# Alternating six TensorE products between two PSUM banks, in a three-layer interaction network

### What is the reference?

```python
prev = x                                   # [1024, 39, 16]
for k in range(3):                         # w0: 39*39 x 128, w1 and w2: 128*39 x 128
    h = prev.shape[1]
    z = jnp.einsum('bmd,bhd->bdmh', x, prev).reshape(b, D, m * h)
    t = jnp.einsum('bdc,co->bdo', z, ws[k]) + bs[k]
    t = jnp.transpose(t, (0, 2, 1))
    norm = jnp.sqrt(jnp.sum(t * t, axis=(-2, -1), keepdims=True))
    t = t / norm
    logit.append(t)
    prev = t
return jnp.sum(jnp.concatenate(logit, axis=1), axis=-1)
```

### Which lines change?

The six products of a group were issued as three into the bank of DVE's chunk, then three into that of POOL's. They are now issued in turn, one for each bank. The operands, the number of products and of weight loads, the order of the three within a bank and the slots are as before. The wait for POOL's bank stands ahead of the second product of a group, where it stood ahead of the fourth; the bank of DVE's chunk is announced behind the fifth, where it was announced behind the third.

```diff
+                n = v * GROUPS + g
+                to, rows = [], []
                 for e in (DVE, POOL):
-                    rows = slice((2 * h + e) * 128, (2 * h + e + 1) * 128)
-                    n = v * GROUPS + g
+                    rows.append(slice((2 * h + e) * 128, (2 * h + e + 1) * 128))
                     slot = (EVEN_SLOT[n], n % ODD_SLOTS)[e]
-                    to = inner[e][slot][:, 0:w * UNITS]
-                    if e == DVE:
-                        used = max(m for m in range(-EVEN_SLOTS - 1, n) if EVEN_SLOT[m] == slot)
-                        if (used + 1) % GROUPS == 0:
-                            wait(pe, total_ready[DVE], i * PAIRS + (used + 1) // GROUPS)
-                        else:
-                            wait(pe, macs, macs_by(i, used))
-                    else:
-                        wait(pe, products_ready, i * PAIRS * GROUPS + n - ODD_SLOTS + 1)
-                    nc.tensor.matmul(to, ph[k][:, rows], high, start=True, stop=False)
-                    nc.tensor.matmul(to, ph[k][:, rows], low, start=False, stop=False)
-                    nc.tensor.matmul(to, pl[k][:, rows], high, start=False, stop=True).then_inc(inner_ready[e], 1)
+                    to.append(inner[e][slot][:, 0:w * UNITS])
+                slot = EVEN_SLOT[n]
+                used = max(m for m in range(-EVEN_SLOTS - 1, n) if EVEN_SLOT[m] == slot)
+                if (used + 1) % GROUPS == 0:
+                    wait(pe, total_ready[DVE], i * PAIRS + (used + 1) // GROUPS)
+                else:
+                    wait(pe, macs, macs_by(i, used))
+                nc.tensor.matmul(to[DVE], ph[k][:, rows[DVE]], high, start=True, stop=False)
+                wait(pe, products_ready, i * PAIRS * GROUPS + n - ODD_SLOTS + 1)
+                nc.tensor.matmul(to[POOL], ph[k][:, rows[POOL]], high, start=True, stop=False)
+                nc.tensor.matmul(to[DVE], ph[k][:, rows[DVE]], low, start=False, stop=False)
+                nc.tensor.matmul(to[POOL], ph[k][:, rows[POOL]], low, start=False, stop=False)
+                nc.tensor.matmul(to[DVE], pl[k][:, rows[DVE]], high, start=False, stop=True
+                                 ).then_inc(inner_ready[DVE], 1)
+                nc.tensor.matmul(to[POOL], pl[k][:, rows[POOL]], high, start=False, stop=True
+                                 ).then_inc(inner_ready[POOL], 1)
```

### What did one profiled run look like?

One profiled execution on the slowest core, in us unless ns is written; L12 is line 12 of the kernel. 1 busy time (PEld: TensorE's weight loads), 2 busy tenths in 40 slices (PEclk: granted clock), 3 DMA queues, 4 the chain that ended last, 5 costly groups with the idle time before them and its releaser, 6 DMA issues.

```text
span 2007.0 us, 34320 instructions
## 1 busy us (share of the span) xinstructions
PE 1968.5 (98%) x8576; PEld 1562.3 (78%) x8576; DVE 1748.4 (87%) x6061; ACT 1546.5 (77%) x5323; POOL 1636.9 (82%) x998
## 2 busy tenths in 40 slices
PE   4999999999999999999999999999999999999997
PEld 3777788777887777877778877778777788777786
DVE  4988998888988889988889888899888898888997
ACT  3877787777887777877778877778777788777786
POOL 3888888888888888888888888888888888888887
PEclk9999999999999999999999999999999999999999
DMA  8210011110111111111101111011111011110000
GB/s 217 55 41 22 23 42 42 40 39 6 42 42 40 41 21 25 41 42 40 38 7 42 42 40 41 20 26 42 42 40 38 7 42 42 40 42 5 4 5 2
DMA packets 56977, 73.63 MB, mean 37 GB/s; under 512 B 16953, under 2 KB 26794, under 8 KB 56778
## 3 DMA queue, kind: packets, MB, share of 16 engines
q1 hardware_dynamic: 54603, 70.60, 15.2%
q10 hardware_dynamic: 2175, 0.85, 0.2%
HBM read 69.86 MB, written 1.57 MB: 36 GB/s over the span
## 4 chain that ended last, share of the span: by engine, by line
PE 97%; POOL 1%; DMA 1%; DVE 0%; issue 0%; ACT 0%; ACTq 0%; POOLq 0%
PE inner L740 29%; PE inner L742 28%; PE inner L741 28%; PE acc L686 10%; PE acc L710 1%; PE norms L694 1%; DMA w0t<-w0b 1%; POOL wide L335 1%; POOL wide L346 0%; POOL wide L348 0%; ACTq L439 0%; POOL x L305 0%; ACT products L424 0%; DVE ssq L508 0%; DVE acc L531 0%
## 5 line engine op out<-in xcount | busy, mean ns | idle before, releaser
L424 ACT ACTIVATE products<-inner,xrow 128x128 f32<-128x128 f32 x4992 | 1424.0, 371 | 403.8 <-PE inner L742 399.1
L614 DVE SCALAR_TENSOR_TENSOR part<-inner,xrow,part 128x128 f32<-128x128 f32 x4608 | 1312.1, 344 | 164.4 <-PE inner L742 151.5
L740 PE MATMUL inner<-wh,ph 128*128 128x512 f32 (+1 forms) x2560 | 1089.9, 426 | 3.6 <-ACT ph L409 3.6
L335 POOL TENSOR_TENSOR wide<-wide,products 128x1024 f32<-128x1024 f32 (+1 forms) x384 | 887.1, 2310 | 196.7 <-ACT products L424 187.0
L742 PE MATMUL inner<-wh,pl 128*128 128x512 f32 (+1 forms) x2560 | 989.4, 386 | 0.0
L741 PE MATMUL inner<-wl,ph 128*128 128x512 f32 (+1 forms) x2560 | 988.3, 386 | 0.0
L740 PEld LDWEIGHTS inner<-wh,ph 128*128 128x128 f32 x2560 | 481.7, 188 | 137.1 <-DVE part L614 29.7
L741 PEld LDWEIGHTS inner<-wl,ph 128*128 128x128 f32 x2560 | 482.2, 188 | 133.4 <-issue 52.2
L742 PEld LDWEIGHTS inner<-wh,pl 128*128 128x128 f32 x2560 | 480.8, 188 | 92.8
L335 POOL TENSOR_TENSOR wide<-products 128x1024 f32<-128x1024 f32 x128 | 306.7, 2396 | 108.7 <-ACT products L424 108.5
L686 PE MATMUL acc<-x,w0s 117*128 117x512 f32 (+1 forms) x448 | 230.1, 597 | 20.9 <-DVE x L305 20.9
(11 more groups left out here) (37 smaller groups left out, 589.0 us busy)
## 6 DMA issues: line engine op xcount, KB each, us to landing
x<-x SPq DMA_DIRECT2D x62, 546.0 KB
x<-x SPq DMA_DIRECT2D x31, 468.0 KB
xa<-x SPq DMA_DIRECT2D x31, 234.0 KB
xrow<-xr SPq DMA_DIRECT2D x64, 78.0 KB, 3.7
ws<-w SPq DMA_DIRECT2D x8, 512.0 KB, 11.3
out<-outb SPq DMA_DIRECT2D x96, 16.0 KB, 1.4
x<-x SPq DMA_DIRECT2D x3, 312.0 KB
ws<-w SPq DMA_DIRECT2D x2, 448.0 KB, 14.3
```

The source lines that it names most:

```text
L335: nc.gpsimd.tensor_tensor(wide[:, 0:n], before, product_pair(v, q)[:, 0:n], ALU.add).then_inc(adds, 1)
L424: ins = nc.scalar.activation(products[:, n % PRODUCT_SLOTS, cols], inner[POOL][n % ODD_SLOTS][:, cols], ACT.Copy, scale=xrow[layer - 1][:, ...
L614: ins = nc.vector.scalar_tensor_tensor(to, source, scalar, sum_, ALU.mult, ALU.add)
L740: nc.tensor.matmul(to, ph[k][:, rows], high, start=True, stop=False)
```

### How long did it take before?

| | before |
|---|---|
| time, median of 3 runs | 2009.84 us (2009.45 to 2009.99) |
| the profiled execution's own time | 2008.78 us |
| its span | 2007.0 us |
| granted TensorE clock, mean | 0.996 |
| TensorE busy (PE) | 1968.5 us, 98% |
| TensorE weight loads (PEld, overlapping) | 1562.3 us, 78% |
| VectorE busy (DVE) | 1748.4 us, 87% |
| GpSimd busy (POOL) | 1636.9 us, 82% |
| ScalarE busy (ACT) | 1546.5 us, 77% |
| chain that ended last | PE 97%, all else 3% |

### Did it help?

New time over old: 1.0158, so slower.

| | before | after |
|---|---|---|
| time, median | 2009.64 us | 2041.72 us (2040.83 to 2042.17) |
| ratio | | 1.0158, 95% interval 1.0147 to 1.017 |
| the profiled execution's own time | 2008.78 us | 2040.83 us |
| its span | 2007.0 us | 2039.0 us |
| TensorE busy (PE) | 1968.5 us | 2001.3 us, 98% |

A forecast was written before the change was run, and what follows sets the result against it. The prediction took TensorE (busy 98% of the span) to bound the kernel. ScalarE's 36 us, VectorE's 6 us and 0 to 13 us from the undisturbed loop made about 45 us; forecast 2053 us, between 2022 and 2095, chance of slower 0.88.

The forecast's parts named there:

- alternating the banks saves TensorE nothing: TensorE's 128x512 products start every 0.227 us with or without a change of bank, so alternating removes no TensorE work.
- the slot's slack falls from 0.47 to 0.02 us: POOL's bank, two slots: claimed two products (0.45 us) earlier, leaving 0.02 of 0.47 us between ScalarE's release and the weight load.
- The case for "not slower": POOL's slot is needed only at the matmul, 0.22 us after its weight load: about 2010 us; chances 0.03 faster, 0.09 within 0.2%.
- ScalarE's work between banks costs 5 x 0.23 us a tile, 36 us: Squares, roots and roundings make ScalarE 0.23 us late; TensorE waits at about five places a tile, 31 tiles: 36 us.
- the undisturbed loop misses by 0 to 0.01 us a group, up to 13 us: In 1,280 groups without extra ScalarE work, POOL's slot may come 0 to 0.01 us late, adding 0 to 13 us.
- VectorE's lateness costs 0.2 us a tile at its slots, 6 us: VectorE's bank, three slots, is handed over 0.45 us later; about 0.2 us per tile lost where VectorE enters a full stretch late.

### Why was the prediction right, and where its sum was not?

**The main cause.** In the alternating order TensorE claims the PSUM slot of POOL's chunk two products (0.45 us) earlier in each group, and ScalarE, which goes round only two such slots, hasn't freed it at 13 of the 40 groups of a tile. Moving that wait alone, in the old order of products, gave 2033.63 us and so cost 24.7 us of the 32. The rest comes from VectorE, told of its bank 0.45 us later: that alone cost 18.1 us, and on top of the earlier claim 8.1 us; the other 10 us are hidden by the waits for ScalarE, which hold TensorE back ahead of the place where it waits for VectorE. Both moves together without alternating a single product gave 2041.74 us, the change 2041.72 us.

**That alternating the banks saves TensorE nothing: right.** Read from product starts of 0.227 us with and without a change of bank. The equal times of the alternating kernel and of the old order with both moves (2041.72 and 2041.74 us) show that it costs nothing either.

**That the slot's slack falls from 0.47 to 0.02 us: right for the undisturbed loop.** Slack is the time from ScalarE's release of a slot to the weight load that takes it again. It was read from the trace of before: ScalarE frees a bank at 1002.46, the load that takes it again starts at 1002.93. With the wait one product (0.227 us) earlier the ratio was 1.0003 (0.9994 to 1.0012), with two it was 1.0126. With ScalarE 55 ns faster in each of the four activations of a bank, all waits for it went and the time fell from 2041.72 to 2022.31 us, though the products alternated.

**The case for "not slower", that the slot is needed only at the matmul and not at its weight load 0.22 us ahead: wrong, but not without effect.** By it the time would have stayed at 2010 us. The load itself waits for ScalarE: in group 8 of one tile of the trace after, the load for POOL's first product starts at 983.74 instead of 983.45. Part of its delay is made up: that load is 0.29 us late, the next product but 0.18. Over 28 tiles the loads of groups 0, 3 and 8 are 0.20 to 0.33 us late, the products behind them 0.09 to 0.22, each time 0.11 us less. So about half of the 0.22 us lead is there to swallow delays at these groups. The Trainium skill, page TensorE: Matmul & The Clock Gate, section "Architectural detail: the array is 16× 32×32, not 1× 128×128", says that TensorE's queue can pull a weight load ahead of matmuls in flight. By that the trace agrees: an undisturbed load starts one product (0.22 us) ahead of its matmul, 1016.15 for the one at 1016.37, and the load of a product with an unmet wait doesn't start.

**That ScalarE's work between banks costs 5 x 0.23 us a tile, 36 us: right in kind, wrong in count and size.** This is the step that failed, and it is what put the sum of about 45 us over the measured 32.1. (2010 and 45 make 2055 us; the forecast was 2053.) ScalarE's extra work costs time at three places in a tile, not five: 0.102 us at group 3, behind a copy of 0.62 us for layer 0; about 0.19 at group 8 and 0.160 at group 29, each behind a square of 0.71 to 0.74 us. That is 0.45 us a tile or 14 us. The places behind the shorter roundings of half a bank (0.47 to 0.49 us) lost 0.035 us at most. The costliest place, group 0 with 0.205 us or 6 us in all, was not among those counted: there ScalarE does nothing extra, but the group before has three fields instead of four and takes 1.07 us instead of 1.36. So the term measured 20 us, and it came that near only because the place left out made up for a part of those counted too many. The trace of before would have told. The slack of all groups can be read there (mean of 28 tiles, us):

| group | slack before | two products of that group | shift less slack | group longer after |
|---|---|---|---|---|
| 0 | 0.18 | 0.45 | 0.27 | 0.205 |
| 3 | 0.29 | 0.45 | 0.17 | 0.102 |
| 8 | 0.19 | 0.45 | 0.26 | 0.19 (without the norms) |
| 29 (three fields) | 0.11 | 0.35 | 0.24 | 0.160 |
| the nine small ones | 0.47 to 0.49 | 0.45 | below 0 | 0.02 to 0.03 each |

Each of the four loses about 0.07 us less than the shift exceeds its slack. With the claim only one product earlier the excess is 0.06 us at most, and almost nothing was lost (2009.54 us against 2009.17). Group 0 in the trace of before:

```profile
1017.84 1.95 ACT L424 ACTIVATE products<-inner,xrow 128x128 f32<-128x128 f32 x7 [0.21 <-PE inner L742]
...
1019.17 0.19 PEld L740 LDWEIGHTS inner<-wh,ph 128*128 128x128 f32 x1
1019.40 0.39 PE L740 MATMUL inner<-wh,ph 128*128 128x512 f32 x1
```

ScalarE frees the slot at 1018.99 (1017.84 + 1.15, its first four activations) and the load that takes it starts at 1019.17, 0.18 us later and not 0.47.

**That the undisturbed loop misses by 0 to 0.01 us a group, up to 13 us: right.** Nine groups a tile take about 0.026 us longer each, 0.236 together or 7 us. They grow alike (0.20 us) when only the wait for POOL's slot is moved, and not (0.01 us) when only VectorE is told late or when ScalarE is faster, so they are ScalarE's too.

**That VectorE's lateness costs 0.2 us a tile at its slots, 6 us: the size was near, the place was wrong.** The waits for VectorE's slots stayed what they were (27.8 us, 115 times, against 28.2 us, 117 times). It came at the small matmul for the norms behind group 8, which must have VectorE's sum of squares: its wait grew from 0.11 to 0.22 us a tile, 3.6 us more than before. (With the earlier claim alone that wait was gone; therefore the late news costs 8.1 us on top of it.) That is small only because TensorE is held up by ScalarE ahead of it; with the late news alone it grew by 0.45 us a tile. And the slots are next in line: with VectorE told late and the norms moved one group later, 10.9 of 18.1 us stayed, most of it at the slot of group 10.

**What stays open.** Why the products of a group stay 4 ns apart from their usual distance after a load that is only 0.04 us late was not tested, and neither was what part of a load's delay can be made up: the 0.07 to 0.11 us are read from the traces.

### What carries over to other kernels?

Interleaving two accumulation chains over two banks was free for TensorE here, where products already started back to back, but it made both banks' lives longer: the second is claimed earlier, the first is handed over later. Before reordering, read for every bank the distance from its release to its next claim, at the tightest place of the loop (a short last group, extra work of the reading engine) and not at a quiet one; here a shift well below that cost nothing, one of the same size 0.02 to 0.03 us, and one above it the excess less 0.07 us, on the engine that bounds the kernel. Two waits one behind the other overlap, so one taken away brings out the other.

The Trainium skill, page Perfetto Trace Analysis, section "Matmuls", advises rotating independent groups through different banks so that reading one overlaps the next group's matmuls. The kernel before did that; with two banks open at a time, the same five banks gave less overlap here, as the 24.7 us of the earlier claim show.

### What did the runs show of the hardware?

A weight load that waits for a slot starts 0.05 us after ScalarE's last activation on the slot has ended, at all thirteen places of a tile (0.050 to 0.053 us in 28 tiles). Where such a load was 0.20 to 0.33 us late in a group of four fields, the products behind it were 0.11 us less late than the load.

A claim that is late by a few hundredths of a microsecond shows in no list of waits and yet costs: six product starts 0.231 us apart on average instead of 0.227, in nine groups of a tile, 7 us in all.

And a PE busy share of 98% stood at 98% while 32 us of waiting were added. The records overlap, 0.39 us long at starts 0.227 us apart: the one at 983.45 reaches to 983.84, past the late start at 983.74. That late one is itself recorded as 0.50 us and covers the next gap.
